# Attention and a frequency-split convolution on one core: the batch-norm constants and GpSimd's power move behind the first image's projection loop

## The chip, the cores and the metric

The kernel runs on one core of a Trainium2 chip. The metric is the time of one execution on the device in microseconds (us), as the median of several runs. A kernel's instructions are issued in order on each engine: TensorE (PE in the profile, its weight loads PEld), VectorE (DVE), ScalarE (ACT), GpSimd (POOL) and SyncE (SP), which starts the DMA transfers here. The engines wait for each other by semaphores.

## The reference

Four images of 256 channels and 64 x 64 pixels go through a self-attention and then through a convolution layer that splits the image into low and high frequencies. Cut to what matters:

```python
q, k, v = Wq @ xf, Wk @ xf, Wv @ xf                    # 32, 32 and 256 channels, 4096 pixels
attn = softmax(q.T @ k / sqrt(32))
x = gamma * (Wo @ (v @ attn.T)) + x

low  = mean of each 2 x 2 block of x;  high = x - up2(low)
low  = prelu(bn(mag_w @ low + mag_b))
hs   = prelu(bn(phase_w @ concat(high, high shifted by a row) + phase_b))   # the first C channels
out  = up2(low) + hs

bn(t) = (t - mean) * gamma * rsqrt(var + 1e-5) + beta
```

The batch norm with the bias ahead of it is one scale and one offset per output channel: `A = gamma * (var + eps) ** -0.5` and `B = (bias - mean) * A + beta`. There are 2 x 256 of each, so 4 numbers per partition.

## The kernel before

Each image is cut into 8 chunks of 512 pixels (`NCH`), with the channels in two halves of 128 partitions. The attention works in 32 turns, one per chunk of queries: scores of all 4096 keys, exponentials on ScalarE, the low halves of the probabilities on VectorE, and three f16 products per tile on TensorE that stand in for a product of higher precision. Into every turn are woven the projections of a chunk of the next image, the maxima of the next queries' scores, and the output convolution of the chunk before. Before the turns stands a front that is run once and prepares image 0. Its order is written by hand on each engine:

- SyncE loads the weights, the parameters and the 8 chunks of image 0 (L287 to L298).
- ScalarE rounds chunk after chunk to the high half (L583, L609, L616: `xbh` for even, `hh` for odd chunks), and GpSimd subtracts it from the input to make the low half (`low_x0`, L1016: `xbl` and `hl`, four instructions a chunk). The semaphores are `even_hi` and `odd_hi`, then `x_split`.
- VectorE scans all chunks for the largest magnitude (L762), and `find_scale` (L767 to L777) makes a scale of it. In its middle GpSimd reduces over the partitions (`reduce_bound`, L1028 and L1029: `partition_all_reduce`). The scale `uscale` is needed for the values' projection. The same is done later for each further image.
- Ahead of each image's turns GpSimd does `reduce_bound` and VectorE `find_scale`; ScalarE waits for the scale and only then begins the turns (`before_image`).
- The projection of a chunk on TensorE (`first_projections`, L442) needs the chunk's low half and free banks (`proj_free`): first keys and queries, then two maxima of an earlier chunk, then the values (the `u` matmuls, 24 of them), then two more maxima. ScalarE copies the high parts out (`take_projections`, L592 to L599), VectorE the low parts (`take_projection`: one key step L800 and two value steps L803 per chunk, which free the banks). The first two chunks stand ahead of a loop; the loop takes chunks 2 to 7, two at a time (L463, L612, L854).
- Behind the loop VectorE does the last eight maxima (L814), the shift of the queries (L818 to L826), and then `find_scale` of image 1.
- The batch-norm constants: VectorE adds eps to the variance (L787, `var`) and takes 1 from the slope of the PReLU (L788, `al1`), GpSimd raises `var` to the power -0.5 (L1035, `rstd`), and VectorE makes `bnA` and `bnB` from it in four steps (L790 to L793). These are 128 x 4 elements each. The semaphores are `var_ready`, `rstd_ready` and `bn_ready`. ScalarE waits for `bn_ready` at L622, behind its last projection; the constants are read in the turns (L658, L664).
- GpSimd also splits the convolution weights (L1043, L1044), behind the last of the front's chunks.

Of the kernel before, what the change touches and what calls it, by code (L numbers as in the profile page):

```python
# [37 lines left out]
EPS = 1e-5  # L38
# [55 lines left out]
def attention_conv(nc, x, wqk, wv, wo, phase_w, mag_w, params, gamma, alpha, out, q_dram):  # L94
    f32, f32r, f16 = mybir.dt.float32, mybir.dt.float32r, mybir.dt.float16
    ALU, ACT, AX = mybir.AluOpType, mybir.ActivationFunctionType, mybir.AxisListType
# [5 lines left out]
    with ctx:  # L102
        def sb(name, shape, dt=f32):
            return ctx.enter_context(nc.sbuf_tensor(name, shape, dt))

        def sem(name):
            return ctx.enter_context(nc.semaphore(name))
# [11 lines left out]
        par = sb("par", [128, 5, 2, CT])  # L119
        var = sb("var", [128, 2, CT])  # L120
        half = sb("half", [128, 2, CT])
        spare = sb("spare", [128, 4])
        quarter = sb("quarter", [128, 1])
        rstd = sb("rstd", [128, 2, CT])
        bnA = sb("bnA", [128, 2, CT])
        bnB = sb("bnB", [128, 2, CT])
        al1 = sb("al1", [128, 1])
# [61 lines left out]
        var_ready, bn_ready = sem("var_ready"), sem("bn_ready")  # L189
# [13 lines left out]
        low4_ready, rstd_ready, banks_set, pmax_reduced = sem("low4_ready"), sem("rstd_ready"), sem("banks_set"), sem("pmax_reduced")  # L203
# [43 lines left out]
        def spread(buf, t):  # L247

            return buf[:, t, :].rearrange("p (h w a) -> p h w a", h=HR, a=1).to_broadcast([128, HR, WID // 2, 2])
# [475 lines left out]
        def _(dve):  # L725
            chain = [0]

            def done(ins):

                chain[0] += 1  # L730
                ins.then_inc(dstep, 1)
                dve.wait_ge(dstep, chain[0])
# [50 lines left out]
            dve.wait_ge(scanned0, NCH)  # L783
            find_scale(0, 0)


            done(nc.vector.tensor_scalar(var[:, :, :], par[:, 4, :, :], EPS, None, ALU.add))  # L787
            nc.vector.tensor_scalar(al1[:, :], al1[:, :], 1.0, None, ALU.subtract).then_inc(var_ready, 1)  # L788
            dve.wait_ge(rstd_ready, 1)
            done(nc.vector.tensor_tensor(bnA[:, :, :], par[:, 1, :, :], rstd[:, :, :], ALU.mult))  # L790
            done(nc.vector.tensor_tensor(bnB[:, :, :], par[:, 0, :, :], par[:, 3, :, :], ALU.subtract))
            done(nc.vector.tensor_tensor(bnB[:, :, :], bnB[:, :, :], bnA[:, :, :], ALU.mult))
            nc.vector.tensor_tensor(bnB[:, :, :], bnB[:, :, :], par[:, 2, :, :], ALU.add).then_inc(bn_ready, 1)  # L793

            def take_projection(i, s, step):

                dve.wait_ge(proj_hi, 6 * i + 3 * s + step + 1)
# [31 lines left out]
            def scan_next(i, s):  # L829

                dve.wait_ge(scan_loaded[s], (i + 1) * 16)
                scan(amax[:, 1, ds(2 * i + s, 1)], (xr, xs)[s][:, :, :], scanned)
# [18 lines left out]
                    scan_next(0, 0)  # L851
            low_q(1)
            scan_next(0, 1)
            with dve.Fori(1, NCH // 2) as i:  # L854
                for s in range(2):
                    first_chunk(i, s)
                    scan_next(i, s)
            dve.wait_ge(proj_free, 4 + 3 * NCH)
            nc.vector.memset(uh[1][:, :, C:C + 1], 1.0)

# [141 lines left out]
        @block.gpsimd  # L1002
        def _(pool):

            nc.gpsimd.memset(ident[:, :], 0.0).then_inc(pool_step, 1)
            pool.wait_ge(pool_step, 1)
            nc.gpsimd.affine_select(out=ident[:, :], in_=ident[:, :], compare_op=ALU.not_equal, fill=1.0, base=0,
                                    pattern=[[-1, 128]], channel_multiplier=1).then_inc(consts, 1)

            nc.gpsimd.memset(spare[:, 0:1], 0.0).then_inc(out_ready, 1)  # L1010
            nc.gpsimd.memset(spare[:, 1:2], 0.0).then_inc(high_ready, 1)
            def low_x(s, lo, xs, hi, count):
                pool.wait_ge(x_hi[s], count)
                for t in range(CT):
                    for px in (slice(0, CH // 2), slice(CH // 2, CH)):
                        ins = nc.gpsimd.tensor_tensor(lo[:, t, px], xs[:, t, px], hi[:, t, px].bitcast(f32), ALU.subtract)  # L1016
                ins.then_inc(x_split[s], 1)

            def low_x0(c):
                s = c % 2  # L1020
                xs = x0[s][:, c // 2] if c < NCH else xb[:, :, :]
                low_x(s, (xbl[:, :, :], odd_lo)[s], xs, (xbh[:, :, :], odd_hi)[s], c // 2 + 1)

            def reduce_bound(image):

                pool.wait_ge(bound, image + 1)

                nc.gpsimd.tensor_tensor(bndspare[:, :], bnd[:, 0:1], bnd[:, 0:1], ALU.add)  # L1028
                nc.gpsimd.partition_all_reduce(bndall[:, :], bnd[:, :], 128, bass.bass_isa.ReduceOp.max).then_inc(reduced, 1)  # L1029

            low_x0(0)
            low_x0(1)
            reduce_bound(0)
            pool.wait_ge(var_ready, 1)
            nc.gpsimd.tensor_tensor(rstd[:, :, :], var[:, :, :], half[:, :, :], ALU.pow).then_inc(rstd_ready, 1)  # L1035

            for c in range(2, NCH + 1):
                low_x0(c)

            pool.wait_ge(conv_w_hi, 1)  # L1040
            for i in range(CT):
                for t in (2 * i, 2 * i + 1):
                    nc.gpsimd.tensor_tensor(wp[1][:, t, :], wraw_p[:, t, :], wp[0][:, t, :].bitcast(f32), ALU.subtract)  # L1043
                nc.gpsimd.tensor_tensor(wm[1][:, i, :], wraw_m[:, i, :], wm[0][:, i, :].bitcast(f32),  # L1044
                                        ALU.subtract).then_inc(conv_w_split, 1)

            def add_up(g):
                pool.wait_ge(zneg_ready, g + 1)
                nc.gpsimd.tensor_tensor(zlow[:, :, :], zlow[:, :, :], zlneg[:, :, :], ALU.add)  # L1049
                for t in range(CT):  # L1050
                    for px in (slice(0, CH // 2), slice(CH // 2, CH)):
                        ins = nc.gpsimd.tensor_tensor(z[:, t, px], z[:, t, px], zneg[:, t, px], ALU.add)  # L1052
                ins.then_inc(prelu_ready, 1)
                pool.wait_ge(prelu_ready, g + 1)
                for t in range(CT):
                    zr = z[:, t, :].rearrange("p (h two w s) -> p two h w s", h=HR, two=2, s=2)
                    for r in range(2):
                        ins = nc.gpsimd.tensor_tensor(zr[:, r], zr[:, r], spread(zlow, t), ALU.add)  # L1058
                ins.then_inc(out_ready, 1)

            def turn(g, parity, c, plan, scans):
                split_frequencies(pool, nc.gpsimd, plan, g)
                if plan is FULL:
                    low_x(0, xbl, xb, xbh, g + EVEN_FIRST + 1)
                low_conv_in(pool, nc.gpsimd, g)
                add_up(g)

            turns(pool, turn, lambda image, parity: reduce_bound(image + 1))
# [32 lines left out]
```

## Time and profile before

| | us |
|---|---|
| median of 3 runs | 2370.56 |
| lowest and highest | 2370.53, 2370.84 |
| span of the profiled execution | 2369.9 |
| TensorE busy | 2294.1 |
| VectorE busy | 1784.5 |
| ScalarE busy | 1369.1 |
| GpSimd busy | 720.0 |

The span runs from the first to the last instruction of one profiled execution; the medians are of executions that are timed as a whole. The views show, for each instruction or group, its start and duration in us, the line of the kernel, what it writes and reads, how often it stands there in a row, and in brackets how long its engine stood idle before it and what ended this. "issue" names idle time whose end the profile can't put down to another engine. The granted clock is 1.00 at 2.4 GHz and 0.50 at 1.2 GHz.

### The profile page before, as it was taken

How to read it: one execution, taken by the hardware profiler on the slowest of the kernel's cores; microseconds unless marked ns; L12 is line 12 of the kernel's file. 1: busy time of each engine (PE TensorE's matmuls, PEld its weight loads, DVE VectorE, ACT ScalarE, POOL GpSimd, SP SyncE). 2: the span in 40 equal slices, each digit the busy share in tenths (PEclk: the TensorE clock that was granted, in tenths of full speed). 3: DMA queues.
4: the chain of work that ended last, by engine and by line, in shares of the span. 5: the costliest groups of instructions: out<-in, count | busy, mean ns of one | idle time of the engine just before them, and what ended most of it. 6: DMA issues, size and time to landing. Idle time of an engine off the chain costs nothing.

```text
span 2369.9 us, 48520 instructions
## 1 busy us (share of the span) xinstructions
PE 2294.1 (97%) x16885; PEld 1845.1 (78%) x16885; DVE 1784.5 (75%) x2838; ACT 1369.1 (58%) x2547; POOL 720.0 (30%) x891
## 2 busy tenths in 40 slices
PE   5799999999989999999999999999999999999997
PEld 4588888887878888888877888878887777777786
DVE  6777887777777777887776877777887777778764
ACT  3456665555655656665655655656665555565564
POOL 2232332232332232332232323232332223133222
PEclk7899999999999999999999999999999999999998
DMA  4201110000110001110000100000000000000000
GB/s 155 66 19 40 40 40 31 31 28 30 40 41 32 30 19 40 40 40 31 31 27 23 31 31 31 13 18 31 31 31 22 22 12 9 21 21 21 21 18 19
DMA packets 42119, 75.50 MB, mean 32 GB/s; under 512 B 4864, under 2 KB 6144, under 8 KB 42080
## 3 DMA queue, kind: packets, MB, share of 16 engines
q1 hardware_dynamic: 42080, 75.00, 9.8%
q8 instruction: 22, 0.36, 0.1%
q14 instruction: 17, 0.14, 0.0%
HBM read 55.59 MB, written 19.40 MB: 32 GB/s over the span
## 4 chain that ended last, share of the span: by engine, by line
PE 91%; issue 4%; DVE 2%; ACT 1%; POOL 1%; DMA 0%; SPq 0%; DVEq 0%; ACTq 0%; POOLq 0%
PE O L521 19%; PE O L523 18%; PE O L522 18%; PE M L374 14%; PE M L411 10%; PE S L482 10%; PE M L392 1%; ACT p L641 1%; DVE pl L899 1%; PE M L417 1%; DMA uh<-in_x 0%; DVE on L894 0%; POOL z L1052 0%; PE O L374 0%; ACT ph L638 0%
## 5 line engine op out<-in xcount | busy, mean ns | idle before, releaser
L521 PE MATMUL O<-uh,ph 128*128 128x257 f16 x4096 | 1136.0, 277 | 2.3 <-DVE pl L899 1.9
L523 PE MATMUL O<-uh,pl 128*128 128x257 f16 x4096 | 1122.6, 274 | 0.0
L522 PE MATMUL O<-ul,ph 128*128 128x256 f16 x4096 | 1119.8, 273 | 0.0
L638 ACT ACTIVATE ph<-S 128x512 f16<-128x512 f32 x1024 | 612.3, 598 | 705.0 <-PE S L482 704.4
L814 DVE TENSOR_REDUCE pmax<-M 128x1 f32<-128x512 f32 (+1 forms) x1024 | 679.7, 686 | 329.1 <-PE M L411 317.1
L899 DVE TENSOR_TENSOR pl<-p,ph 128x512 f16<-128x512 f32 x1024 | 782.1, 764 | 136.6 <-ACT p L641 131.3
L641 ACT ACTIVATE p<-S 128x512 f32<-128x512 f32 x1024 | 609.3, 595 | 0.8 <-DVE pl L899 0.2
L521 PEld LDWEIGHTS O<-uh,ph 128*128 128x128 f16 x4096 | 401.0, 98 | 263.2 <-issue 142.5
L482 PE MATMUL S<-qcur,kst 128*128 128x512 f32 x1024 | 486.0, 479 | 21.7 <-ACT p L641 16.9
L523 PEld LDWEIGHTS O<-uh,pl 128*128 128x128 f16 x4096 | 401.9, 98 | 51.2
L522 PEld LDWEIGHTS O<-ul,ph 128*128 128x128 f16 x4096 | 405.1, 99 | 38.9
L411 PE MATMUL M<-kst,qst 96*128 (+1 forms) x1024 | 378.3, 411 | 8.8 <-DVE pmax L814 6.9
L1049 POOL TENSOR_TENSOR zlow<-zlow,zlneg 128x256 f32<-128x256 f32 x32 | 35.4, 1108 | 787.3 <-DVE zneg L913 787.3
L482 PEld LDWEIGHTS S<-qcur,kst 128*128 128x128 f32 x1024 | 193.5, 191 | 36.9 <-ACT p L641 18.0
L411 PEld LDWEIGHTS M<-kst,qst 96*128 96x128 f32 x1024 | 195.8, 192 | 32.4 <-issue 7.3
L256 POOL TENSOR_TENSOR pair<-y 128x256 f32<-128x256 f32 x64 | 52.3, 838 | 481.0 <-DVE y L905 481.0
L277 POOL TENSOR_TENSOR hl<-high,hh 128x256 fp32r<-128x256 f32 x128 | 104.1, 844 | 252.8 <-ACT lh L671 252.8
L374 PE MATMUL M<-hh,wp 128*128 128x512 f32 x528 | 145.6, 398 | 0.0
L664 ACT ACTIVATE z<-M,bnB,bnA 128x512 f32<-128x512 f32 x66 | 51.3, 777 | 118.4 <-PE M L374 118.4
L1052 POOL TENSOR_TENSOR z<-z,zneg 128x256 f32<-128x256 f32 x128 | 119.5, 963 | 0.0
L374 PEld LDWEIGHTS M<-hh,wp 128*128 128x128 f32 x528 | 100.0, 190 | 21.0
L1058 POOL TENSOR_TENSOR z<-z,zlow 128x256 f32<-128x256 f32 x128 | 98.1, 795 | 2.5
(147 smaller groups left out, 1702.5 us busy)
## 6 DMA issues: line engine op xcount, KB each, us to landing
xr<-in_x SPq DMA_DIRECT2D x37, 512.0 KB, 3.6
out_y<-z SPq DMA_DIRECT2D x32, 512.0 KB, 2.8
xb<-in_x SPq DMA_DIRECT2D x25, 512.0 KB, 3.6
xs<-in_x SPq DMA_DIRECT2D x21, 512.0 KB, 3.7
qraw<-q_scratch SPq DMA_DIRECT2D x99, 64.0 KB, 1.8
ul<-in_x SPq DMA_DIRECT2D x4, 512.0 KB, 8.1
uh<-in_x SPq DMA_DIRECT2D x4, 512.0 KB, 8.7
q_scratch<-qsave SPq DMA_DIRECT2D x32, 64.0 KB, 1.6
```

The source lines that it names most:

```text
L277: ops.tensor_tensor(hl[:, t, 1 + r:1 + r + HR, :], high[:, t, r:r + HR, :], hh[:, t, 1 + r:1 + r + HR, :].bitcast(f32), ALU.subtract)
L374: ins = nc.tensor.matmul(bank, a, b, start=(i == 0), stop=(i == len(products) - 1))
L411: return nc.tensor.matmul(bank[:, :], qst[:, j * 128:(j + 1) * 128], kst[0:96, keys_at], start=True, stop=True)
L482: nc.tensor.matmul(S[t % 2][:, :], kst[:, at:at + 128], qcur[:, :], start=True, stop=True).then_inc(s_filled, 1)
L521: nc.tensor.matmul(O[j][:, 0:UW], ph[:, t % 4, q], uh[parity][:, t, :], start=(t == 0), stop=False)
L522: nc.tensor.matmul(O[j][:, 0:C], ph[:, t % 4, q], ul[parity][:, t, :], start=False, stop=False)
L523: ins = nc.tensor.matmul(O[j][:, 0:UW], pl[:, t % 4, q], uh[parity][:, t, :], start=False, stop=(t == MT - 1))
L638: nc.scalar.activation(ph[:, t % 4, :], S[t % 2][:, :], ACT.Exp, scale=SCALE)
L641: nc.scalar.activation(p32[:, t % 2, :], S[t % 2][:, :], ACT.Exp, scale=SCALE).then_inc(probs_ready, 1)
L814: nc.vector.tensor_reduce(pmax[:, j, ds(m, 1)], bank[:, :], AX.X, ALU.max).then_inc(free, 1)
L899: nc.vector.tensor_tensor(pl[:, t % 4, :], p32[:, t % 2, :], ph[:, t % 4, :], ALU.subtract).then_inc(lo_ready, 1)
L1052: ins = nc.gpsimd.tensor_tensor(z[:, t, px], z[:, t, px], zneg[:, t, px], ALU.add)
```

## The change

Two pieces of VectorE's program and one of GpSimd's are moved; no instruction is added, dropped or altered. On VectorE, `var` and `al1` move from behind the scale of image 0 to just ahead of the projection loop, and the wait for the power with the four steps for `bnA` and `bnB` to just behind that loop. On GpSimd, the power with its wait moves from behind the first reduction to behind the split of the convolution weights.

```diff
--- before.py
+++ after.py
@@ -783,15 +783,6 @@
             dve.wait_ge(scanned0, NCH)
             find_scale(0, 0)
 
-
-            done(nc.vector.tensor_scalar(var[:, :, :], par[:, 4, :, :], EPS, None, ALU.add))
-            nc.vector.tensor_scalar(al1[:, :], al1[:, :], 1.0, None, ALU.subtract).then_inc(var_ready, 1)
-            dve.wait_ge(rstd_ready, 1)
-            done(nc.vector.tensor_tensor(bnA[:, :, :], par[:, 1, :, :], rstd[:, :, :], ALU.mult))
-            done(nc.vector.tensor_tensor(bnB[:, :, :], par[:, 0, :, :], par[:, 3, :, :], ALU.subtract))
-            done(nc.vector.tensor_tensor(bnB[:, :, :], bnB[:, :, :], bnA[:, :, :], ALU.mult))
-            nc.vector.tensor_tensor(bnB[:, :, :], bnB[:, :, :], par[:, 2, :, :], ALU.add).then_inc(bn_ready, 1)
-
             def take_projection(i, s, step):
 
                 dve.wait_ge(proj_hi, 6 * i + 3 * s + step + 1)
@@ -851,10 +842,17 @@
                     scan_next(0, 0)
             low_q(1)
             scan_next(0, 1)
+            done(nc.vector.tensor_scalar(var[:, :, :], par[:, 4, :, :], EPS, None, ALU.add))
+            nc.vector.tensor_scalar(al1[:, :], al1[:, :], 1.0, None, ALU.subtract).then_inc(var_ready, 1)
             with dve.Fori(1, NCH // 2) as i:
                 for s in range(2):
                     first_chunk(i, s)
                     scan_next(i, s)
+            dve.wait_ge(rstd_ready, 1)
+            done(nc.vector.tensor_tensor(bnA[:, :, :], par[:, 1, :, :], rstd[:, :, :], ALU.mult))
+            done(nc.vector.tensor_tensor(bnB[:, :, :], par[:, 0, :, :], par[:, 3, :, :], ALU.subtract))
+            done(nc.vector.tensor_tensor(bnB[:, :, :], bnB[:, :, :], bnA[:, :, :], ALU.mult))
+            nc.vector.tensor_tensor(bnB[:, :, :], bnB[:, :, :], par[:, 2, :, :], ALU.add).then_inc(bn_ready, 1)
             dve.wait_ge(proj_free, 4 + 3 * NCH)
             nc.vector.memset(uh[1][:, :, C:C + 1], 1.0)
 
@@ -1031,8 +1029,6 @@
             low_x0(0)
             low_x0(1)
             reduce_bound(0)
-            pool.wait_ge(var_ready, 1)
-            nc.gpsimd.tensor_tensor(rstd[:, :, :], var[:, :, :], half[:, :, :], ALU.pow).then_inc(rstd_ready, 1)
 
             for c in range(2, NCH + 1):
                 low_x0(c)
@@ -1043,6 +1039,9 @@
                     nc.gpsimd.tensor_tensor(wp[1][:, t, :], wraw_p[:, t, :], wp[0][:, t, :].bitcast(f32), ALU.subtract)
                 nc.gpsimd.tensor_tensor(wm[1][:, i, :], wraw_m[:, i, :], wm[0][:, i, :].bitcast(f32),
                                         ALU.subtract).then_inc(conv_w_split, 1)
+
+            pool.wait_ge(var_ready, 1)
+            nc.gpsimd.tensor_tensor(rstd[:, :, :], var[:, :, :], half[:, :, :], ALU.pow).then_inc(rstd_ready, 1)
 
             def add_up(g):
                 pool.wait_ge(zneg_ready, g + 1)
```

GpSimd's program from the first reduction on, before. `bndspare` and `bndall` belong to the reduction, `ISA` after it is a pool-configuration instruction:

```order
L1028 TENSOR_TENSOR bndspare<-bnd 128x1 [waits bound]
L1029 ISA
L1029 ISA bndall<-bnd 128x3
L1035 ISA
L1035 TENSOR_TENSOR rstd<-var,half 128x4 [waits var_ready]
L1016 TENSOR_TENSOR xbl<-ul,xbh 128x256 [waits even_hi]
L1016 TENSOR_TENSOR xbl<-ul,xbh 128x256 x3
```

And in the changed kernel, where the subtraction is L1014:

```order
L1026 TENSOR_TENSOR bndspare<-bnd 128x1 [waits bound]
L1027 ISA
L1027 ISA bndall<-bnd 128x3
L1014 ISA
L1014 TENSOR_TENSOR xbl<-ul,xbh 128x256 [waits even_hi]
L1014 TENSOR_TENSOR xbl<-ul,xbh 128x256 x3
```

The configuration instruction stays behind the reduction and now stands ahead of the subtraction of chunk 2, without a wait of its own. The power's new place on GpSimd, with no configuration instruction ahead of it:

```order
L1039 TENSOR_TENSOR wp<-high,wp 128x256 x2
L1040 TENSOR_TENSOR wm<-p,wm 128x256
L1044 TENSOR_TENSOR rstd<-var,half 128x4 [waits var_ready]
L224 UNCONDITIONAL_BRANCH
L1026 TENSOR_TENSOR bndspare<-bnd 128x1 [waits bound]
```

Between the weights' split and the second image's reduction there was nothing before. VectorE's program behind the scale of image 0, before:

```order
L777 RECIPROCAL uscale<-prod 128x1
L787 TENSOR_SCALAR var<-par 128x4
L788 TENSOR_SCALAR al<-al 128x1 [waits dstep]
L790 TENSOR_TENSOR bnA<-par,rstd 128x4 [waits rstd_ready]
L791 TENSOR_TENSOR bnB<-par 128x4 [waits dstep]
L792 TENSOR_TENSOR bnB<-bnB,bnA 128x4 [waits dstep]
L793 TENSOR_TENSOR bnB<-bnB,par 128x4 [waits dstep]
L800 TENSOR_TENSOR kst<-O,kst 32x512 [waits proj_hi]
```

And in the changed kernel, where the key step L791 follows the scale at once:

```order
L777 RECIPROCAL uscale<-prod 128x1
L791 TENSOR_TENSOR kst<-O,kst 32x512 [waits proj_hi]
L794 SCALAR_TENSOR_TENSOR ul<-O,uscale,uh 128x512 [waits proj_hi] x2
L762 TENSOR_REDUCE amax<-xr 128x1 [waits scan_even_loaded]
L791 TENSOR_TENSOR kst<-O,kst 32x512 [waits proj_hi]
L794 SCALAR_TENSOR_TENSOR ul<-S,uscale,uh 128x512 [waits proj_hi] x2
L801 TENSOR_TENSOR qst<-qraw,qst 32x512 [waits q_hi]
```

The six instructions between the scale and the first key step are gone from there. Behind the loop, on VectorE in the changed kernel, from the loop's last scan to the first of the eight maxima:

```order
L762 TENSOR_REDUCE amax<-xs 128x1
L847 REGISTER_ALU
L847 COMPARE_AND_BRANCH
L852 TENSOR_TENSOR bnA<-par,rstd 128x4 [waits rstd_ready]
L853 TENSOR_TENSOR bnB<-par 128x4 [waits dstep]
L854 TENSOR_TENSOR bnB<-bnB,bnA 128x4 [waits dstep]
L855 TENSOR_TENSOR bnB<-bnB,par 128x4 [waits dstep]
L857 MEMSET uh 128x32 [waits proj_free]
L860 MEMSET O 128x1 x4
L805 TENSOR_REDUCE pmax<-M 128x1 [waits m0_filled]
```

The four steps and their wait now stand between the loop and the last maxima.

## Rows read from the trace of the kernel before

**Rows 1.** The page: busy time per engine, and TensorE over 40 equal slices.
```profile
PE 2294.1 (97%) x16885; PEld 1845.1 (78%) x16885; DVE 1784.5 (75%) x2838; ACT 1369.1 (58%) x2547; POOL 720.0 (30%) x891
...
PE   5799999999989999999999999999999999999997
```

**Rows 2.** Chain of waits, 19 to 60 us: start, us, what.
```profile
21.70 5.83 issue
27.53 0.39 POOL bndall L1029
...
29.03 5.86 issue
...
46.39 4.31 PE O L374 x24
...
54.28 2.89 PE S L374 x24
```

**Rows 3.** Timeline of the front: start, us, engine, line, out<-in, count, idle before.
```profile
27.95 0.16 DVE L769 TENSOR_TENSOR prod<-bndall 128x1 f32<-128x1 f32 x1 [6.51 <-POOL bndall L1029]
28.14 0.16 DVE L771 TENSOR_TENSOR prod<-prod,bndall 128x1 f32<-128x1 f32 x1
...
28.61 0.15 DVE L777 RECIPROCAL uscale<-prod 128x1 f32<-128x1 f32 x1
...
29.95 1.05 ACT L609 ACTIVATE xbh<-ul 128x1024 fp32r<-128x1024 f32 x1
...
34.23 0.62 ACT L611 ACTIVATE qst<-qraw 96x512 fp32r<-96x512 f32 x1
34.88 1.05 POOL L1035 TENSOR_TENSOR rstd<-var,half 128x4 f32<-128x4 f32 x1 [6.96 <-issue]
35.93 2.76 POOL L1016 TENSOR_TENSOR xbl<-ul,xbh 128x256 fp32r<-128x256 f32 x4
35.97 0.70 DVE L790 TENSOR_TENSOR bnA<-par,rstd 128x4 f32<-128x4 f32 x1 [6.95 <-POOL rstd L1035]
...
38.07 0.65 DVE L793 TENSOR_TENSOR bnB<-bnB,par 128x4 f32<-128x4 f32 x1
...
39.46 1.41 DVE L803 SCALAR_TENSOR_TENSOR ul<-O,uscale,uh 128x512 f16<-128x512 f32 x2
...
40.93 1.22 PE L374 MATMUL O<-xbh,wkq 128*128 128x512 f32 x2 [16.29 <-DVE ul L803]
...
44.19 0.68 DVE L810 TENSOR_TENSOR qst<-qraw,qst 32x512 fp32r<-32x512 f32 x1
...
45.17 1.22 PE L411 MATMUL M<-kst,qst 96*128 x2 [1.32 <-DVE qst L810]
```

**Rows 4.** Timeline of the projection loop's end, the same columns.
```profile
84.32 0.72 POOL L1044 TENSOR_TENSOR wm<-p,wm 128x256 fp32r<-128x256 f32 x1
...
85.54 1.21 DVE L762 TENSOR_REDUCE amax<-xs 128x1024 f32 x1
...
96.58 0.16 DVE L767 TENSOR_REDUCE bnd<-amax 128x1 f32<-128x8 f32 x1
```

**Rows 5.** Timeline of the first turn; the last two rows are GpSimd's alone.
```profile
104.69 0.39 ACT L632 ACTIVATE oraw<-O 128x257 f32<-128x257 f32 x1 [21.26 <-DVE uscale L777]
...
106.10 0.79 PE L482 MATMUL S<-qcur,kst 128*128 128x512 f32 x1 [3.88 <-ACT p L641]
...
122.01 1.63 POOL L256 TENSOR_TENSOR pair<-y 128x256 f32<-128x256 f32 x2 [18.43 <-DVE y L905]
...
128.99 3.24 POOL L1016 TENSOR_TENSOR xbl<-xb,xbh 128x256 fp32r<-128x256 f32 x4 [0.43 <-ACT xbh L704]
```

**Rows 6.** One line of the kernel: what GpSimd's queue runs for the power.
```profile
L1035 POOLq MODIFY_POOL_CONFIG  x2: 82/82/83, 27.9 to 27.9; - x2
```

**Rows 7.** Stretches of 2 us: busy time per engine, then TensorE's granted clock (PEclk).
```profile
48.00:50.00 2.00, 2.00 (x13) 2.00 (x13) 0.16 (x1) 0.69 (x1) 0.00 (x0) 0.62 0.57 210
...
110.00:112.00 2.00, 2.00 (x15) 1.56 (x15) 1.94 (x4) 1.55 (x4) 0.00 (x0) 0.76 0.04 8
```

## The prediction

> **What bounds the kernel now.** Read the page's totals first: TensorE is busy for 97% of the span, and its line over 40 slices stands at 9 from slice 3 to the end [rows 1]. Only the first two slices are loose. The change touches code that runs once, inside the first 105 us, so what counts is how much earlier the attention turns can start; behind that point the same work follows. The second view is the chain of waits from 19 to 60 us [rows 2]. It goes through the scale of the first image (GpSimd's reduction over the partitions), then 5.86 us of "issue", then GpSimd's power (34.88), then VectorE's four batch-norm steps, and only then to VectorE's first projection steps. So the constants for the batch norm, which nobody reads before the first turn's convolution, stand ahead of the projection loop on both engines. The third view is the timeline. It gives the durations [rows 3], the end of the loop [rows 4] and the first turn [rows 5].
>
> In numbers: VectorE has the scale at 28.76 (28.61 + 0.15), and its next useful step, the key rows of chunk 0, comes only after the constants end at 38.72 (38.07 + 0.65). TensorE resumes at 40.93, when it has both what VectorE frees (39.46 + 1.41 = 40.87) and GpSimd's low half of chunk 2, ready at 38.69 (35.93 + 2.76) [rows 3].
>
> **Part 1: VectorE loses the constants at the front.** The wait for the power (7.0 us) and four steps (35.97 to 38.72, 2.75 us) go [rows 3]. VectorE then does the key step from about 28.8, the two value steps (1.41), the scan of the next image's chunk, the same three steps of chunk 1, and waits for ScalarE's rounded queries, which end at 34.85 (34.23 + 0.62) whatever VectorE does; the low query step then takes 0.68, to about 35.6 [rows 3]. The banks of chunk 0 are free at about 31.0 (two value steps from 29.5), so VectorE is no longer what TensorE waits for. GpSimd is late next.
>
> **Part 2: GpSimd's power moves, its load does not.** Before the power the sequence is: the reduction ends (27.53 + 0.39 [rows 2]), a pool-configuration instruction runs at 27.9 [rows 6], and the engine does nothing visible until 34.88 [rows 3]. The order of the changed kernel shows that this configuration step stays behind the reduction, now ahead of the subtraction for chunk 2, and carries no wait. I take it that the 6.97 us belong to that step: then the subtraction starts at 34.88 in place of 35.93, a gain of only the power's own 1.05 us. The bounds: if the step takes as long as the one ahead of the reduction (21.70, 5.83 us [rows 2]), it ends at 33.74, and the gain is 2.2; if its time starts only when the first instruction behind it may go, the rivals below hold. I keep 34.88, since it is the row of the step itself.
>
> A price comes on top. VectorE's low query step, with two SBUF inputs, now falls at 34.9, together with the subtraction. VectorE's four constants, 4 elements wide with two SBUF inputs, took 0.65 to 0.70 us beside the subtraction against 0.16 for the same kind of step while GpSimd stood still [rows 3]; and later, beside VectorE's busy turns, the four subtractions took 3.24 us instead of 2.76 [rows 5]. I charge the whole collision to GpSimd, 0.65 (bounds 0 and 0.68): subtractions end at 34.88 + 2.76 + 0.65 = 38.29, and TensorE resumes at 38.35 instead of 40.93. **Gain 2.58.**
>
> The Trainium skill (SBUF — State Buffer, Who interferes with whom) says that a VectorE instruction with two SBUF inputs and a GpSimd instruction that reads SBUF exclude each other for a whole instruction. The trace agrees: each of the four constants ends with one of the subtractions, 0.65 to 0.70 us apart.
>
> **Part 3: the query wait inside the first chunk.** TensorE stood 1.32 us before the first maxima, for VectorE's low query step at 44.19 [rows 3]. That step now ends at 35.6, before TensorE even resumes. **Gain 1.32**, and nothing takes its place: VectorE then has only a scan (1.2 us) and the two added instructions `var` and `al1` (0.15 each) before the loop, and reaches it at about 37.2, four us before TensorE's first keys are there.
>
> **Part 4: TensorE's clock.** The 24 value matmuls of chunk 2 took 4.31 us in the chain, those of chunk 3 2.89 [rows 2], since the granted clock rose from 1.2 to 2.4 GHz only inside 48 to 50: its mean of 0.62 puts the rise at 49.5 [rows 7], 8.6 us after TensorE had resumed with the pause of part 3 in between. After 106.10, without such a pause, it rose at 111.0 (mean 0.76 over 110 to 112 [rows 7]), 4.9 us after the resume. Part 3 removes the pause, so I take 4.9: the rise comes at 43.2. The value matmuls start at 46.39 - 2.58 - 1.32 = 42.49, run 0.7 us at the low clock at 0.22 each (before, 1.2 us were left after the rise, which is 10 matmuls at 2.89 / 24 = 0.12, so 14 ran in the 3.1 us ahead of it), that is 3 of them, and the other 21 at 0.12: 3.2 against 4.31. **Gain 1.1**; with a rise 8.6 us after the resume all 24 are slow (5.3), a loss of 1.0.
>
> From here the loop carries the shift on: its chain goes maxima on VectorE, maxima and values on TensorE, ScalarE, VectorE [rows 2], all of which move together, and no DMA ends a wait in it. The loop ends **5.0 us earlier**.
>
> **Part 5: the constants come back behind the loop.** GpSimd ends the split of the convolution weights at 85.04 and VectorE its loop at 86.75 (85.54 + 1.21) [rows 4], both less 5.0. The power (1.05) ends at 86.09, 0.66 us before VectorE asks: hidden, if it costs only itself. The four steps now run beside a GpSimd with nothing to do, at 0.16 each and 0.19 apart (27.95 to 28.14 [rows 3]): 0.78 with the hand-over from the scan. These lie open: queued behind them on VectorE are the last eight maxima, the query's shift and the bound of image 1 (96.58 [rows 4]), for which TensorE and GpSimd wait; ScalarE's wait for the constants is no matter, as it stood until 104.69 for the scale [rows 5]. **Cost 0.8.** At the price of the old place it would be 2.75.
>
> The reduction of image 1 and the first turn follow, at 104.69 and 106.10 before [rows 5]. The rise of the clock there (4.9 us after the resume) may move by about 1.1 either way against the first turn, which at half speed is worth 0.55. I put 0 in the sum and keep 0.55 for the range.
>
> **Sum.** 2.58 + 1.32 + 1.1 - 0.8 = 4.2 us. The profiled execution spans 2369.9 us, so 2365.7; the measured median is 2370.56, 0.66 above this span, and the forecast is 2370.56 - 4.2 = 2366.4. Its own bounds: a load that ends at 33.74 (+1.1), no collision (+0.65), a rise at once (+0.3) and the first turn (+0.55) give 6.8; a late rise (-2.1) and the first turn (-0.55) give 1.5. That is 2363.8 to 2369.1.
>
> **Rivals.** *B: the load begins with the first instruction that uses it.* For: from the moment VectorE released the power, 29.03, it took 5.86 us to its start, nearly the 5.83 ahead of the reduction [rows 2]; 6.97 counted from the reduction's end match no other row. Then the subtraction, whose input is ready at 31.00 (29.95 + 1.05 [rows 3]), starts at 36.88 and ends at 39.64; TensorE resumes at 39.70, gain 1.23 in place of 2.58, sum 2.85: 2367.7. Against: after the next image's reduction the first GpSimd instruction starts at 122.01, and its 18.43 us of idle time are put down to VectorE's input, with no such gap behind it [rows 5].
>
> The Trainium skill (GPSIMD Engine Reference, 2.1 Instruction dispatch) says that the first call of a freshly loaded kernel pays an instruction load of about 6 us, counted without the wait for its event. By that rule rival B, or C, is the course, at 2367.7 or 2367.1; the 5.86 agrees with it, the row at 122.01 speaks against it for a plain addition.
>
> *C: the load belongs to the power alone.* The plain subtraction needs none, as at 122.01. Then it starts at 31.02, TensorE resumes at 33.84, and the loop ends 7.09 + 1.32 + 1.1 = 9.5 earlier; but the power pays 5.86 + 1.05 at its new place, GpSimd ends it at 85.04 + 6.91 = 91.95 in before's time, and VectorE, with the maxima behind it, waits 5.2. Sum 9.5 - 5.2 - 0.8 = 3.5: 2367.1. *C2:* the same without a load at the new place: 8.7, 2361.9.
>
> *D: slower.* Both pay: the subtraction at the front as in B (3.65 gained), and the power 5.86 again at its new place, where VectorE waits 5.2 + 0.8: 2.35 lost, 2372.9. It decides once VectorE's wait there exceeds 2.85. Against: in the kernel before, the subtraction right behind the power paid nothing (35.93 [rows 3]).
>
> **How the numbers follow.** A, the sum above: 0.52; B 0.12; C 0.22; C2 0.09; D 0.05. A change of 0.2% (4.74 us) is about what a measurement of this kernel can tell from no change. Faster by more: 0.20 of A, 0.03 of C, C2: 0.32. Slower by more: 0.03 of D. Within: 0.65. The range takes A but its last ends, B and C, and leaves out C2 and D: 2364.0 to 2368.8.
>
> **What would show it.** The first subtraction behind the reduction at 34.9 (A), 36.9 (B) or 31.0 (C, C2); TensorE's resume at 38.3, 39.7 or 33.8; no wait before the first maxima; the granted clock up before 44; no wait of VectorE for the power and 0.8 us for its four steps; ScalarE's first copy of the first turn near 100.6 instead of 104.69. The prediction is wrong if the power shows several us ahead of it behind the loop, or if the loop's chunks take another time than before.

## The result and the profile after

| | before | after |
|---|---|---|
| median of 21 runs each, us | 2371.81 | 2368.34 |
| lowest and highest, us | 2369.36, 2374.86 | 2367.11, 2371.22 |
| span of the profiled execution, us | 2369.9 | 2365.5 |

The ratio is 0.9986 with a 95% interval of 0.9979 to 0.9992: 3.5 us by the medians, 1.9 to 5.0 by the interval. Against the 2370.56 of the three runs shown ahead of the prediction, the time itself, 2368.34, lies 1.9 above the 2366.4 that was forecast. It is inside the range; the gain by the medians is 0.7 under the 4.2 of the sum.

The front of the changed kernel, in the timeline (start, us, engine, line, what, count, idle time before it and what ended it):

```profile
21.26 0.16 DVE L767 TENSOR_REDUCE bnd<-amax 128x1 f32<-128x8 f32 x1
...
27.75 0.38 POOL L1027 PARTITION_ALL_REDUCE bndall<-bnd  x1 [6.06 <-issue]
...
29.74 1.41 DVE L794 SCALAR_TENSOR_TENSOR ul<-O,uscale,uh 128x512 f16<-128x512 f32 x2
...
35.10 0.68 DVE L801 TENSOR_TENSOR qst<-qraw,qst 32x512 fp32r<-32x512 f32 x1 [0.62 <-ACT qst L611]
35.15 3.27 POOL L1014 TENSOR_TENSOR xbl<-ul,xbh 128x256 fp32r<-128x256 f32 x4 [7.01 <-issue]
...
38.56 1.22 PE L374 MATMUL O<-xbh,wkq 128*128 128x512 f32 x2 [14.45 <-POOL xbl L1014]
...
41.28 0.75 PE L411 MATMUL M<-kst,qst 96*128 x2
...
42.40 0.68 DVE L791 TENSOR_TENSOR kst<-O,kst 32x512 f32 x1 [5.09 <-ACT kst L592]
```

These rows answer to [rows 3]. The bound of the first image comes at 21.26, as before (21.28, the same line in the trace of before). GpSimd does nothing visible for 7.01 us behind the reduction, now ahead of the subtraction instead of the power. The low query step and the subtraction meet at 35.1, and the four subtractions take 3.27 us instead of 2.76. TensorE waits for GpSimd alone and resumes at 38.56. Its maxima follow at 41.28 with no wait named, where 1.32 us stood before, and VectorE stands 5.09 us ahead of the first key step of the loop: it has come early. It had freed the banks of chunk 0 at 31.15 already (29.74 + 1.41), 9.9 us behind the bound instead of 19.6 (40.87 less 21.28).

The chain of waits of the changed kernel shows the same (start, us, what), and answers to [rows 2]:

```profile
21.68 6.07 issue
...
31.24 3.92 issue
35.15 3.28 POOL xbl L1014 x4
...
42.03 2.84 PE O L374 x24
```

The power and the four constants are gone from the chain. The 24 value matmuls of chunk 2 take 2.84 us instead of 4.31. The reason is in the stretches of 2 us (per engine busy time, then the granted clock):

```profile
40.00:42.00 2.00, 2.00 (x8) 1.64 (x7) 0.00 (x0) 0.37 (x1) 1.18 (x2) 0.61 0.08 23
106.00:108.00 2.00, 2.00 (x16) 1.79 (x15) 1.94 (x4) 1.05 (x3) 0.00 (x0) 0.90 0.03 8
```

A mean of 0.61 over 40 to 42 puts the rise to 2.4 GHz at 41.5, 3.0 us after the resume; before, it came 8.6 us after it [rows 7]. In the first turn the mean of 0.90 over 106 to 108 puts it at 106.4, 5.5 us after TensorE's resume at 100.89 (shown below), where it was 4.9 before.

The end of the loop and the two steps behind it, answering to [rows 4] and [rows 5]:

```profile
78.58 0.72 POOL L1040 TENSOR_TENSOR wm<-p,wm 128x256 fp32r<-128x256 f32 x1
...
79.26 1.06 POOL L1044 TENSOR_TENSOR rstd<-var,half 128x4 f32<-128x4 f32 x1
...
79.81 1.21 DVE L762 TENSOR_REDUCE amax<-xs 128x1024 f32 x1
...
80.93 0.15 DVE L852 TENSOR_TENSOR bnA<-par,rstd 128x4 f32<-128x4 f32 x1
...
81.51 0.16 DVE L855 TENSOR_TENSOR bnB<-bnB,par 128x4 f32<-128x4 f32 x1
...
91.50 0.16 DVE L767 TENSOR_REDUCE bnd<-amax 128x1 f32<-128x8 f32 x1
...
99.48 0.39 ACT L632 ACTIVATE oraw<-O 128x257 f32<-128x257 f32 x1 [21.79 <-DVE uscale L777]
...
100.89 0.80 PE L482 MATMUL S<-qcur,kst 128*128 128x512 f32 x1 [3.53 <-ACT p L641]
```

GpSimd's power runs at once behind the weights' split and is done at 80.32, before VectorE's scan ends. The constants take 0.15 to 0.16 us each; from the start of the last scan to the bound of the second image it is 11.69 us, where it was 11.04 [rows 4]. ScalarE's first copy of the first turn comes at 99.48, 5.2 us earlier.

Four points of the front measure where the time goes, counted from the bound of the first image (VectorE L767), since that bound itself comes up to 1 us earlier or later with the input's DMA at the start. In this table and below, "load" is GpSimd's idle time around a configuration step:

| kernel | TensorE's resume | start of the loop's last scan | bound of image 1 | rise of the clock after the resume |
|---|---|---|---|---|
| before | 19.65 | 64.26 | 75.30 | 8.6, with a pause |
| after | 17.30 | 58.55 | 70.24 | 3.0 |
| power at the front | 18.16 | 59.99 | 71.68 | 4.2 |
| constants in the gap | 17.02 | 59.65 | 70.68 | 6.1 |
| split on VectorE | 11.09 | 56.76 | 68.45 | 8.6, with a pause |
| load ahead | 11.11 | 52.55 | 64.24 | 3.4 |
| the change again | 16.86 | 58.79 | 70.48 | 4.4 |
| load ahead, constants hidden | 12.64 | 54.18 | 65.21 | 3.6 |
| the same, split on VectorE | 5.40 | 51.16 | 62.19 | 9.6, with a pause |
| before, load ahead | 14.01 | 58.81 | 69.84 | 8.8, with a pause |

All are differences of starts in the timelines, in us. The rises are worked out as above, from the mean granted clock of the stretch of 1 or 2 us in which it changes; "pause" is TensorE's wait for the low query step between the resume and the rise.

### The profile page after: what moved, and what is told of

Its sections match the earlier page's. It is cut to its first block, busy times and chain, and to the rows that moved or that the text cites. A ratio compares the mean times of both kernels' runs of the same rounds, so it can differ in the third digit from the quotient of the medians.

```text
span 2365.5 us, 48520 instructions
## 1 busy us (share of the span) xinstructions
PE 2292.9 (97%) x16885; PEld 1843.7 (78%) x16885; DVE 1782.5 (75%) x2838; ACT 1369.4 (58%) x2547; POOL 720.5 (30%) x891
## 4 chain that ended last, share of the span: by engine, by line
PE 91%; issue 3%; DVE 2%; POOL 1%; ACT 1%; DMA 0%; SPq 0%; DVEq 0%; ACTq 0%; POOLq 0%
PE O L521 19%; PE O L523 18%; PE O L522 18%; PE M L374 14%; PE M L411 10%; PE S L482 10%; PE M L392 1%; ACT p L641 1%; DVE pl L897 1%; PE M L417 1%; DMA uh<-in_x 0%; PE O L374 0%; DVE on L892 0%; POOL z L1051 0%; ACT ph L638 0%
```

## The experiments

**The power back at the front.** The edit, against the changed kernel:

```diff
             find_scale(0, 0)
+            done(nc.vector.tensor_scalar(var[:, :, :], par[:, 4, :, :], EPS, None, ALU.add))
+            nc.vector.tensor_scalar(al1[:, :], al1[:, :], 1.0, None, ALU.subtract).then_inc(var_ready, 1)
...
             scan_next(0, 1)
-            done(nc.vector.tensor_scalar(var[:, :, :], par[:, 4, :, :], EPS, None, ALU.add))
-            nc.vector.tensor_scalar(al1[:, :], al1[:, :], 1.0, None, ALU.subtract).then_inc(var_ready, 1)
...
             reduce_bound(0)
+            pool.wait_ge(var_ready, 1)
+            nc.gpsimd.tensor_tensor(rstd[:, :, :], var[:, :, :], half[:, :, :], ALU.pow).then_inc(rstd_ready, 1)
...
-            pool.wait_ge(var_ready, 1)
-            nc.gpsimd.tensor_tensor(rstd[:, :, :], var[:, :, :], half[:, :, :], ALU.pow).then_inc(rstd_ready, 1)
```

> One half of the change alone: VectorE's wait and four steps stay behind the loop, the power goes back to its old place on GpSimd (eps and the slope go back to the front on VectorE with it). My theory: the configuration step's 7.0 us start with the step itself, so the power starts at about 35.1 and pushes chunk 2's subtraction by its own 1.06 us, less what the collision with the low query step no longer costs (0.5): TensorE resumes 0.5 to 1.1 us later than the 38.56 of the changed kernel, and the span is 0.5 to 1.1 longer, so most of the gain stays. Rival 1 (the power's move is the larger part): the gain over the kernel before is halved or gone, 2 to 4 us longer than the changed kernel. Rival 2 (VectorE's part is everything): no difference, TensorE at 38.5.

Its timeline, from the low query step to TensorE's resume:

```profile
35.89 0.68 DVE L803 TENSOR_TENSOR qst<-qraw,qst 32x512 fp32r<-32x512 f32 x1 [0.42 <-ACT qst L611]
36.05 1.45 POOL L1033 TENSOR_TENSOR rstd<-var,half 128x4 f32<-128x4 f32 x1 [7.12 <-issue]
...
37.48 2.77 POOL L1014 TENSOR_TENSOR xbl<-ul,xbh 128x256 fp32r<-128x256 f32 x4
...
40.39 1.22 PE L374 MATMUL O<-xbh,wkq 128*128 128x512 f32 x2 [16.33 <-POOL xbl L1014]
```

Measured: 2369.12 against 2371.39 of before on the same chip, ratio 0.9988 (0.9979 to 0.9997). The load is in front of the power now and again takes 7.1 us. The power meets the low query step, takes 1.45 us instead of 1.05, and then the subtraction runs. TensorE resumes 0.9 to 1.3 us later than in the two profiles of the changed kernel (18.16 against 17.30 and 16.86), a little past what I expected, since the collision moved from the subtraction to the power instead of ending. In the profiles both rivals fall: most of the gain comes from VectorE's part (3.6 of the 5.1 us at the second bound), and the power's part is 1.2 to 1.4 there, the smaller number against the profile in which the clock rises nearly as late (4.4 and 4.2 us after the resume). The medians alone would not decide it: the gain over before is 2.3 us here and 3.5 or 4.4 in the changed kernel's two groups, so this kernel is 1.2 or 2.2 us longer, where I expected 0.5 to 1.1 and rival 1 had 2 to 4.

**The constants in the gap.**

The function `bn_constants` holds the five lines from behind the loop, which are gone there.

```diff
-            def find_scale(image, parity):
+            def find_scale(image, parity, between=None):
                 nc.vector.tensor_reduce(bnd[:, 0:1], amax[:, parity, :], AX.X, ALU.max).then_inc(bound, 1)
+                if between:
+                    between()
...
-                find_scale(image + 1, 1 - parity)
+                find_scale(image + 1, 1 - parity, None if called else bn_constants)
+                called.append(image)
```

> The changed kernel with VectorE's four steps moved once more: from behind the loop into the 6.8 us in which VectorE waits for the reduction of image 1. My theory: behind the loop they lie open on the path and cost their 0.8 us, so the bound of image 1 comes 0.8 us earlier (near 90.7 instead of 91.50) and the first turn too. Rival: they were hidden there (by TensorE's maxima, which VectorE waits for next), no difference. A second effect, common to both: the clock in the first turn may rise at another moment, up to 0.6 us either way.

Its timeline, from the loop's last scan to the second image's scale:

```profile
80.97 1.21 DVE L762 TENSOR_REDUCE amax<-xs 128x1024 f32 x1
...
92.00 0.16 DVE L767 TENSOR_REDUCE bnd<-amax 128x1 f32<-128x8 f32 x1
92.08 0.15 DVE L970 TENSOR_TENSOR bnA<-par,rstd 128x4 f32<-128x4 f32 x1
...
92.68 0.16 DVE L973 TENSOR_TENSOR bnB<-bnB,par 128x4 f32<-128x4 f32 x1
...
98.70 0.16 DVE L771 TENSOR_TENSOR prod<-bndall 128x1 f32<-128x1 f32 x1 [5.86 <-POOL bndall L1034]
```

From the last scan's start to the bound it is 11.03 us (80.97 to 92.00), as in the kernel before, against 11.69 in the changed kernel, and also 11.69 with the power at the front, with the split on VectorE and in the kernel with the load ahead. So the constants lie open behind the loop and cost 0.65 us. The bound itself did not come at 90.7 but at 92.00: the clock rose 6.1 us after the resume instead of 3.0, and the loop ended 1.1 us later than in the changed kernel's first profile, with an identical program up to there. The median is 2366.96 (ratio 0.9980, 0.9971 to 0.9990), which doesn't tell it apart from the changed kernel.

**Chunk 2's low half on VectorE.**

```diff
                 if s == 0:
+                    dve.wait_ge(x_hi[0], 2)
+                    nc.vector.tensor_tensor(xbl[:, :, :], x0[0][:, 1], xbh[:, :, :].bitcast(f32),
+                                            ALU.subtract).then_inc(x_split[0], 1)
                     scan_next(0, 0)
-            for c in range(2, NCH + 1):
+            for c in range(3, NCH + 1):
                 low_x0(c)
```

> The changed kernel with the low half of chunk 2 made by VectorE (one subtraction of 128x1024) instead of GpSimd. My theory: TensorE's resume hangs on GpSimd's configuration step alone, 35.15 to 38.42 with the subtraction. VectorE has the input at 31.2 and is free at 31.1, so the low half is there at about 32.5, TensorE resumes near 32.6 (6 us earlier), waits about 0.5 us for the low query step at 35.8, and the loop ends 5 to 5.5 us earlier: about 5 us off the time. Rival (something else was nearly as late: VectorE's steps, the next chunk's low half on GpSimd, ScalarE's copies): under 2 us.

Its timeline around the added subtraction (VectorE L843):

```profile
31.96 1.22 DVE L843 TENSOR_TENSOR xbl<-ul,xbh 128x1024 fp32r<-128x1024 f32 x1
...
33.32 1.22 PE L374 MATMUL O<-xbh,wkq 128*128 128x512 f32 x2 [9.46 <-DVE xbl L843]
...
35.81 3.23 POOL L1017 TENSOR_TENSOR hl<-uh,hh 128x256 fp32r<-128x256 f32 x4 [6.98 <-ACT hh L609]
...
36.50 1.26 DVE L801 TENSOR_TENSOR qst<-qraw,qst 32x512 fp32r<-32x512 f32 x1
...
38.03 1.21 PE L411 MATMUL M<-kst,qst 96*128 x2 [1.79 <-DVE qst L801]
```

TensorE resumes 6.2 us earlier (11.09 against 17.30), so GpSimd's load and subtraction were what it waited for, and nothing else held the resume. But the loop ends only 1.8 us earlier, where I had expected 5 to 5.5. The low query step comes at 36.50 behind the added subtraction and the scan, takes 1.26 beside GpSimd's subtraction of chunk 3, and TensorE waits 1.79 us for it (0.5 expected); with this pause the clock rises only 8.6 us after the resume, and most value matmuls run at 1.2 GHz. 2366.22 against 2371.39 (ratio 0.9973, 0.9963 to 0.9983): 5.2 us under before, and by the gains of the two groups 0.7 or 1.7 under the changed kernel, not 5. The rival's size was right, and its reason in part: no step was nearly as late at the resume, but the next one, the low query step, which the added subtraction pushes back on VectorE, took 1.79 us of the gain.

**The load ahead of the wait.**

```diff
                 pool.wait_ge(bound, image + 1)
-                nc.gpsimd.tensor_tensor(bndspare[:, :], bnd[:, 0:1], bnd[:, 0:1], ALU.add)
                 nc.gpsimd.partition_all_reduce(bndall[:, :], bnd[:, :], 128, bass.bass_isa.ReduceOp.max).then_inc(reduced, 1)
```

> The changed kernel without the small addition on GpSimd that stands between the wait for the bound and the configuration step ahead of the reduction; the wait then stands at the reduction itself and the configuration step runs ahead of it (the addition's result is read by nobody). My theory (a configuration step's time starts with the step, not with the first instruction that uses it): the reduction of image 0 comes near 22 instead of 27.75 and that of image 1 right behind its bound instead of 6.2 us later; together 11 to 12 us off the time. Rival B (the time starts with the first use): no change, 0 us.

The line of the reduction (what GpSimd's queue runs, count, ns least, median and most, first and last start in us):

```profile
L1026 POOLq MODIFY_POOL_CONFIG  x8: 4/10/11, 15.8 to 1223.1; - x8
```

And the timeline around the two reductions:

```profile
21.77 0.16 DVE L767 TENSOR_REDUCE bnd<-amax 128x1 f32<-128x8 f32 x1
...
22.07 0.39 POOL L1026 PARTITION_ALL_REDUCE bndall<-bnd  x1 [6.24 <-DVE bnd L767]
...
29.77 2.97 POOL L1014 TENSOR_TENSOR xbl<-ul,xbh 128x256 fp32r<-128x256 f32 x4 [7.31 <-issue]
...
86.01 0.16 DVE L767 TENSOR_REDUCE bnd<-amax 128x1 f32<-128x8 f32 x1
86.31 0.39 POOL L1026 PARTITION_ALL_REDUCE bndall<-bnd  x1 [11.47 <-DVE bnd L767]
```

The configuration steps of the reduction's line now begin at 15.8, as soon as GpSimd has done chunk 1, and the reduction follows its bound by 0.3 us (21.77 to 22.07, and 86.01 to 86.31) where it stood 6.2 us behind it. The time of the load starts with the step, not with the first use: rival B is out. The load behind the reduction is there as before, 7.31 us ahead of the subtraction. At the third and fourth reduction the step has no wait to hide in, and GpSimd's idle time ahead of them is 5.72 and 5.49 us, as in the kernel before (5.58 and 5.55). 2357.03 against 2371.39 (ratio 0.9938, 0.9924 to 0.9951), 14.4 us under the kernel before and some 10 to 11 under the changed kernel (3.5 or 4.4 under before in its two groups), just short of the 11 to 12 expected.

**The change again**, unaltered, beside the next three:

> The changed kernel as it is, for a comparison with the other kernels of this group on the same chip. My theory of its first 100 us: from the first scale's bound (VectorE) to the second image's bound 70.3 us as in its first profile, against 75.3 in the kernel before, if the clock rises about 3 us after TensorE's resume; up to 1.5 us more if it rises 6 us after, as in the kernel with the constants in the gap. So 3 to 5 us under the kernel before.

Its timeline, where the query step and the subtraction meet:

```profile
34.94 1.27 DVE L801 TENSOR_TENSOR qst<-qraw,qst 32x512 fp32r<-32x512 f32 x1 [0.62 <-ACT qst L611]
34.95 3.23 POOL L1014 TENSOR_TENSOR xbl<-ul,xbh 128x256 fp32r<-128x256 f32 x4 [6.96 <-issue]
...
38.31 1.22 PE L374 MATMUL O<-xbh,wkq 128*128 128x512 f32 x2 [13.72 <-POOL xbl L1014]
```

2367.18 against 2371.61 (ratio 0.9984, 0.9975 to 0.9993). The starts, 0.01 us apart, don't tell which came first; this time it is the query step that is drawn out, 1.27 instead of 0.68, as if GpSimd had been first, and the four subtractions take 3.23, as in the first profile. So the collision cost GpSimd about half a microsecond whether or not VectorE's step was held up. The second bound stands at 70.48, 4.8 us under before.

**Load ahead and constants hidden.** The edit is that of the load ahead, and the five lines of the constants move from behind the loop to here:

```diff
             maxima(1)
+            dve.wait_ge(rstd_ready, 1)
+            done(nc.vector.tensor_tensor(bnA[:, :, :], par[:, 1, :, :], rstd[:, :, :], ALU.mult))
+            done(nc.vector.tensor_tensor(bnB[:, :, :], par[:, 0, :, :], par[:, 3, :, :], ALU.subtract))
+            done(nc.vector.tensor_tensor(bnB[:, :, :], bnB[:, :, :], bnA[:, :, :], ALU.mult))
+            nc.vector.tensor_tensor(bnB[:, :, :], bnB[:, :, :], par[:, 2, :, :], ALU.add).then_inc(bn_ready, 1)
             dve.wait_ge(m_filled[n % 2], n // 2 + 1)
```

> The changed kernel with the small addition on GpSimd left out, so that the configuration step runs ahead of the wait, and with VectorE's four constants in the 1.27 us in which VectorE waits for TensorE's transposed maxima, ahead of the first turn. My theory: the 0.65 us that the constants cost behind the loop vanish, and the loads ahead of the reductions are hidden: from the end of the loop's last scan to the second bound 11.0 us instead of 11.7, and 11 to 12 us under the changed kernel. Rival: the constants are not hidden there, since the transposes need VectorE or since the wait just moves: no difference from the kernel with the load ahead alone (10.9 under the changed kernel).

Its timeline on VectorE, from the loop's last scan to the second bound:

```profile
75.58 1.21 DVE L762 TENSOR_REDUCE amax<-xs 128x1024 f32 x1
...
83.29 0.15 DVE L865 TENSOR_TENSOR bnA<-par,rstd 128x4 f32<-128x4 f32 x1
...
83.87 0.16 DVE L868 TENSOR_TENSOR bnB<-bnB,par 128x4 f32<-128x4 f32 x1
84.65 0.70 DVE L870 CAST nhi<-M 32x512 fp32r<-32x512 f32 x1 [0.62 <-PE M L417]
...
86.61 0.16 DVE L767 TENSOR_REDUCE bnd<-amax 128x1 f32<-128x8 f32 x1
```

VectorE's wait for the transposed maxima shrinks from 1.27 to 0.62 us by the 0.65 of the constants, and from the last scan to the bound it is 11.03, so the rival falls by these rows. 2355.44 against 2371.61 (ratio 0.9932, 0.9919 to 0.9946), 11.7 us under the changed kernel of the same group, as expected; the time doesn't separate this kernel from the load ahead alone, whose profiled execution was timed at 2355.27, and this one's at 2355.44. The profile shows what ate the 0.65: the front was slower.

```profile
22.49 0.38 POOL L1026 PARTITION_ALL_REDUCE bndall<-bnd  x1 [6.40 <-DVE bnd L767]
...
31.14 2.76 POOL L1014 TENSOR_TENSOR xbl<-ul,xbh 128x256 fp32r<-128x256 f32 x4 [8.27 <-issue]
```

The first bound comes at 21.40 here, and the reduction 1.1 us behind it instead of 0.3, so the load ahead was not hidden to its end; the load behind took 8.27 us instead of 7.31. The second bound stands 1.0 us later than in the kernel with the load ahead (65.21 against 64.24). Why the loads took longer in this execution stays open.

**The same with the split on VectorE.** The edits of the load ahead, of the hidden constants and of chunk 2's low half on VectorE stand together here.

> The kernel with the load ahead and the constants hidden, and chunk 2's low half on VectorE as well. My theory: TensorE resumes near 27 instead of 32.9, waits again for the low query step (VectorE, near 31), and the loop ends 1.5 to 2.5 us earlier than without the split, the rest going to the query wait and a clock that rises late after a resume with a pause: 1 to 2.5 us less time. Rival (with the load ahead GpSimd is no longer late): no gain, or a loss of up to 1 us for the collision of VectorE's and GpSimd's subtractions.

Its timeline, from the subtraction on VectorE to the first maxima:

```profile
26.08 1.23 DVE L843 TENSOR_TENSOR xbl<-ul,xbh 128x1024 fp32r<-128x1024 f32 x1
...
27.44 1.22 PE L374 MATMUL O<-xbh,wkq 128*128 128x512 f32 x2 [3.77 <-DVE xbl L843]
...
31.58 1.22 PE L411 MATMUL M<-kst,qst 96*128 x2 [1.21 <-DVE qst L801]
```

TensorE resumes at 27.44, waits 1.21 us for the query step, and the clock rises 9.6 us after the resume. Still the loop ends, and the second bound stands, 3.0 us earlier than without the split, where I expected 1.5 to 2.5; some of it comes from the 8.27 us of the other profile, which this kernel's TensorE does not wait for. 2353.74 against 2371.61 (ratio 0.9924, 0.9910 to 0.9938): 1.7 us under the kernel without the split, as expected. This is the fastest kernel of the study, 17.9 us under the kernel before and 13.4 under the changed one.

**The kernel before, with the load ahead.** The same small addition on GpSimd is left out, in the kernel before the change.

> The kernel before the change without the small addition, so that the load ahead of the reduction is hidden there too, while the one behind the reduction still stands in front of the power. My theory: the change's gain and the load ahead of the reduction have nothing to do with each other, so this kernel gains 11 to 12 us over the kernel before and stands 3 to 5 us behind the changed kernel with the load ahead (2357.0 in the first group). VectorE waits 7 us for the power as before. Rival: the change only pays because all of the front is late; then the two are equal.

Its timeline, from the power to the first maxima:

```profile
29.77 1.05 POOL L1034 TENSOR_TENSOR rstd<-var,half 128x4 f32<-128x4 f32 x1 [7.29 <-issue]
...
30.86 0.69 DVE L790 TENSOR_TENSOR bnA<-par,rstd 128x4 f32<-128x4 f32 x1 [7.28 <-POOL rstd L1034]
...
35.81 1.22 PE L374 MATMUL O<-xbh,wkq 128*128 128x512 f32 x2 [12.34 <-DVE ul L803]
...
40.02 1.21 PE L411 MATMUL M<-kst,qst 96*128 x2 [1.29 <-DVE qst L810]
```

VectorE again waits 7.28 us for the power and does the constants at 0.65 to 0.69 each, and TensorE again waits 1.29 us ahead of its maxima. 2359.96 against 2371.61 (ratio 0.9952, 0.9939 to 0.9966): 11.7 us gained, as expected. To the second bound the change is worth 5.6 us on top of the load ahead (69.84 against 64.24) and 5.1 without it (75.30 against 70.24), so no dependence shows beyond the scatter of the profiles, and the rival falls. By the medians, from two groups, it is 2.9 us, just under the 3 to 5 expected.

## Why the prediction was right, and where its terms were off

- **What bounds the front, and what is late next** (parts 1 and 2): as predicted. VectorE's wait and constants went, and TensorE then waited for GpSimd's load and subtraction alone. The split on VectorE shows it from the other side, since without GpSimd's subtraction the resume came 6.2 us earlier.
- **The load stays where it was and takes 7.0 us** (part 2): 7.01, 6.92 and 6.96 us ahead of the subtraction in the three profiles with the changed kernel's front, 7.12 ahead of the power, whose inputs come at different times. Its length from the reduction's end, which matched no other row, was its own length after all; the match of 5.86 with 5.83, on which rival B and rival C rested, was chance. The Trainium skill (GPSIMD Engine Reference, 2.1 Instruction dispatch) has a first call of a freshly loaded kernel pay about 6 us, counted without the wait for its event. The 5.5 to 6.2 us ahead of the reductions agree with that figure, and the 6.9 to 8.3 behind them are more. Counted so, the kernel with the load ahead would have a load of only 0.3 us, from the bound at 21.77 to the reduction at 22.07; by the measurement the load ran during the wait.
- **The collision** (part 2): charged at 0.65, measured 0.51 (3.27 against 2.76). The gain at the resume was 2.35 (19.65 to 17.30) instead of 2.58.
- **The query wait** (part 3): gone, 1.32 us, as predicted.
- **The clock** (part 4): the direction was right and the term mis-sized. I took 4.9 us from the resume to the rise and got 3.0 in the first profile; the kernels without a pause show 3.0 to 6.1, those with one 8.6 to 9.6. The values took 2.84 us instead of 3.2, a gain of 1.5 instead of 1.1. What the term left out is what stands ahead of the values: from the resume to the first value matmul it took 3.47 us (38.56 to 42.03) instead of 4.14 (40.93 to 46.39, less the pause of 1.32), a further 0.7 us. With this the clock was worth 2.1 us, beyond even the 1.4 of a rise at once, and the loop ended 5.7 us earlier instead of 5.0.
- **The constants behind the loop** (part 5): open, as predicted, at 0.65 us instead of 0.8. The power was hidden, as it began without a gap behind the weights' split, so D is out; C and C2 are out by the subtraction, which started at 35.15 and not at 31.0.
- **The sum**: 4.2 was forecast; the second bound came 5.1 us earlier in the first profile and 4.8 in the second. The medians show 3.5 and 4.4, on either side of the sum; as the front gave 0.6 to 0.9 more than the sum, that nearness is in part luck. Of the 1.6 us between 5.1 and 3.5 the first profile explains most: its execution was timed at 2367.34, 1.0 under the median of its 21, and from the second bound to the end it took 0.7 longer than the kernel before (2274.0 against 2273.3). Behind that bound the program is the same, but its stages scatter in the profiles: from the second image's reduction to the first step of the output convolution 17.9 to 19.6 us, from the third reduction to the fourth 570.7 to 572.8. The rise of the clock in the first turn, for which the sum had 0, came 5.5 us after the resume in the first profile and 3.0 in the second, against 4.9 before. From the second bound to the end the kernels without the load ahead take 2273.2 to 2274.6, so whether the change itself loses up to a microsecond there stays open.
- **The base**: the step "the measured median is 0.66 above this span" was wrong. The profiled execution of the changed kernel, with a span of 2365.5, was timed at 2367.34, 1.8 above it, so the median of three runs and the profiled execution of before were not of one level. The larger sample puts before at 2371.81, 1.25 higher. This, more than the gain, is why the time came out above the forecast.

The Trainium skill's rule on the shared port (SBUF — State Buffer, Who interferes with whom) agrees with what these traces show: alone the constants took 0.15 to 0.16 us, beside GpSimd's subtractions 0.65 to 0.70, and the query step 1.23 to 1.27 instead of 0.68 in three profiles where it met GpSimd's subtraction.

## What to carry to other kernels

Work that nobody needs yet, standing on two engines between a late value and the loop that waits for it, costs its wait and its length; behind the loop it costs only its length, and in a wait that is there anyway nothing. Ask what is late next before pricing such a move: here VectorE had freed the banks 9.7 us earlier and TensorE resumed 2.35 earlier, since a fixed 7 us on GpSimd, which the move did not touch, came next. A load that starts with its own instruction should stand ahead of the wait, not behind it, where there is a wait to hide it: one small addition less on GpSimd gave more than twice what the whole change gave.

## What was not expected of the hardware

- The load on GpSimd ahead of the reduction runs while the reduction waits for its semaphore, if its configuration step has no wait ahead of it: 15.8 to 22.07, hidden, against 6.1 us in the open. The room is narrow: in the kernel with the constants hidden the step ran at 16.0, and the reduction came 1.1 us behind its bound.
- The load behind the reduction is longer than the one ahead of it, 6.9 to 7.3 us in eight profiles and 8.27 and 8.12 in the two with the constants hidden, against 5.5 to 6.2 in the open.
- The granted clock rose 3.0, 4.4 and 6.1 us after the resume in three executions whose programs were the same up to there. At these restarts a single profile of this kernel says little under a microsecond.
